# Products of zeros between the waits of a cross attention, and another instruction order in the stages behind it

**Profile.** The page is one execution under the profiler, slowest core; times in us unless marked ns, Lnnn a source line. Parts: engine busy times, 40 slices in busy tenths (PEclk is TensorE's granted clock), DMA queues, the critical chain, the costliest instruction groups (busy, mean ns, idle before and its releaser), DMA issues.

```text
span 285.9 us, 11555 instructions; the slowest of 8 cores (280.4 to 285.9 us)
## 1 busy us (share of the span) xinstructions
PE 245.3 (86%) x4969; PEld 154.2 (54%) x4993; DVE 202.5 (71%) x440; ACT 187.6 (66%) x380; POOL 145.4 (51%) x127
## 2 busy tenths in 40 slices
PE   6657897998799999977997799898798899989794
PEld 2535441256686466563573656646366474646673
DVE  1488636799675976967949778687686869659823
ACT  1464542785558868757678576975669677795285
POOL 4240151899925650883916919088190734647100
PEclk9595586899859999999999999999799999999998
DMA  6998000000600023060031600416003100220000
GB/s 150 337 271 272 19 0 3 1 2 5 218 8 2 2 76 80 5 222 2 3 100 55 225 2 17 116 27 222 2 23 105 33 3 6 73 79 2 5 5 14
DMA packets 14097, 19.97 MB, mean 70 GB/s; under 512 B 1696, under 2 KB 10464, under 8 KB 13920
## 3 DMA queue, kind: packets, MB, share of 16 engines
q1 hardware_dynamic: 13760, 19.07, 21.5%
q10 hardware_dynamic: 288, 0.17, 0.3%
HBM read 19.14 MB, written 0.10 MB: 67 GB/s over the span
## 4 chain that ended last, share of the span: by engine, by line
PE 57%; DVE 20%; ACT 12%; issue 6%; DMA 2%; POOL 0%; ACTq 0%; DVEq 0%; POOLq 0%
PE ps L798 15%; PE ps L816 6%; PE ps L890 6%; PE ps L872 6%; PE ps L926 5%; PE ps L844 3%; PE ps L746 3%; DVE xmax L1227 3%; DVE by_sin L1343 3%; PE ps L948 2%; PE ps L721 2%; DMA in_a<-pack_a 2%; DVE ffn_in L1414 2%; ACT raw L1065 2%; ACT L1160 2%
## 5 line engine op out<-in xcount | busy, mean ns | idle before, releaser
L609 POOL TENSOR_TENSOR by_cos<-raw,rot_cos 128x512 f32<-128x512 f32 x41 | 52.1, 1282 | 51.3 <-ACT raw L1065 51.3
L798 PE MATMUL ps<-w_qkv,xs 128*32 128x512 f32 (+1 forms) x656 | 66.9, 518 | 8.2 <-DVE by_sin L1343 3.8
L618 POOL TENSOR_TENSOR by_sin<-by_sin,by_cos 128x512 f32<-128x512 f32 x41 | 51.8, 1280 | 0.6
L1065 ACT COPY raw<-ps 128x512 f32<-128x512 f32 x41 | 23.9, 583 | 18.5 <-PE ps L798 18.2
L798 PEld LDWEIGHTS ps<-w_qkv,xs 128*32 128x32 f32 x656 | 17.5, 111 | 32.5 <-issue 15.4
L1343 DVE TENSOR_TENSOR by_sin<-ps,rot_sin 128x512 f32<-128x512 f32 x41 | 27.8, 682 | 9.4 <-ACT raw L1065 9.1
L624 POOL TENSOR_TENSOR raw<-raw,rinv_high 128x384 f32<-128x384 f32 (+2 forms) x13 | 10.8, 830 | 45.6 <-DVE ps L1377 45.6
L1104 ACT COPY qkT<-ps 128x512 f32<-128x512 f32 x41 | 23.5, 584 | 11.0 <-PE ps L816 10.8
L1352 DVE SCALAR_TENSOR_TENSOR by_sin<-ps,by_sin 128x512 f32<-128x512 f32 x41 | 27.1, 686 | 4.7 <-POOL by_sin L618 2.3
L816 PE MATMUL ps<-in_a,by_sin 128*128 128x128 f32 x164 | 24.8, 283 | 3.3 <-ACT qkT L1104 2.0
L1331 DVE TENSOR_REDUCE ps<-squares 128x8 f32<-128x512 f32 x41 | 26.5, 681 | 0.2 <-ACT squares L1085 0.2
(11 more groups left out here) (131 smaller groups left out, 420.5 us busy)
## 6 DMA issues: line engine op xcount, KB each, us to landing
w_qkv<-Wqkv SPq DMA_DIRECT2D x18, 512.0 KB, 6.9
w_o<-Wo SPq DMA_DIRECT2D x6, 512.0 KB, 4.3
in_c<-pack_c SPq DMA_DIRECT2D x1, 2048.0 KB, 14.8
w<-W SPq DMA_DIRECT2D x6, 341.0 KB, 3.0
w<-W SPq DMA_DIRECT2D x6, 192.0 KB, 3.2
in_w<-pack_w SPq DMA_DIRECT2D x1, 384.0 KB, 9.0
in_a<-pack_a SPq DMA_DIRECT2D x1, 320.0 KB, 5.8
in_w<-pack_w SPq DMA_DIRECT2D x1, 256.0 KB, 8.4
```

Source lines behind the costliest of these rows:

```text
L609: nc.gpsimd.tensor_tensor(by_cos[:, slot].rearrange("p (k h d) -> p k h d", k=2, d=HDIM), raw[:, slot].rearrange("p (k h d) -> p k h d", k ...
L618: nc.gpsimd.tensor_tensor(by_sin[:, slot], by_sin[:, slot], by_cos[:, slot], ALU.add).then_inc(rot_done.sem, 1)
L798: mm = nc.tensor.matmul(ps[WIN * q:WIN * q + WIN, FILL[n % 2], width * i:width * i + width], xs[:, WIN * slot:WIN * slot + WIN], weights[: ...
L1065: nc.scalar.copy(raw[:, FILLED[at][part], :], ps[:, bank, :]).then_inc(raw_copied.sem, 1)
```

**Starting point.**

| | before |
|---|---|
| time, median of 2 | 286.21 us (286.16 to 286.26) |
| the profiled execution | 288.03 us, span of its slowest core 285.9 us |
| spans of the 8 cores | 280.4 to 285.9 us |
| mean granted TensorE clock of a core | 0.92 (slowest core) to 0.94 |
| PE busy | 245.3 us (86%) |
| DVE busy | 202.5 us (71%) |
| ACT busy | 187.6 us (66%) |
| POOL busy | 145.4 us (51%) |
| chain that ended last | PE 57%, DVE 20%, ACT 12%, issue 6% |

**Computes.**

```python
x = x + tanh(g_xattn) * cross_attention(layernorm(x), ctx, ctx, mask)
y = layernorm(x)
for i in range(6):
    y = attn_layer(shift_tokens(y), Wqkv[i], q_scale[i], k_scale[i], Wo[i]) + y
    y = ffn_layer(shift_tokens(y), ln_g[i], ln_b[i], W1[i], b1[i], W2[i], b2[i]) + y
return x + tanh(g_ffn) * y

def local_attention(q, k, v):      # w = 32; keys of the own window and of the one before
    sim = einsum('bhwie,bhwje->bhwij', bq, look(bk)) * 8.0
    attn = softmax(where(mask, -inf, sim))
    return einsum('bhwij,bhwje->bhwie', attn, look(bv))
...
def ffn_layer(x, g, bln, W1, b1, W2, b2):
    a, gate = split((layernorm(x) * g + bln) @ W1 + b1)
    return a * gelu(gate) @ W2 + b2
```

**Patch.**

- `CROSS_ZEROS` puts 33 matmuls of zeros (128x512, bf16) into the cross attention, each group of them ahead of a wait of TensorE or inside one, in a bank that the next matmul overwrites. In `turn_maxima` the wait for `xneg_done` moves behind the other waits and the zeros.
- `WARM_UPS`, the matmuls of zeros ahead of everything, go from 10 to 14.
- All entries of `STARTS` and `WHEN` are others: another order of the local stages on every engine.
- `ZEROS` of the local stages has 127 matmuls in place of 81, at other places; `SPACERS` has 74 1x1 matmuls in place of 155.

```diff
--- before.py
+++ after.py
@@ -42,9 +42,11 @@
 NCH = len(CHUNKS)
 CARRY = 2 * WIN
 STORED = SEQ - CARRY
-WARM_UPS, WARM_WIDTH = 10, 512
+WARM_UPS, WARM_WIDTH = 14, 512
 
 ZEROS_FIRST = 3
+CROSS_ZEROS = {"turn_x": 3, "queries": 1, ("s", 2): 3, ("max", 0): 6, ("t", 0): 2, ("max", 1): 2, ("t", 2): 3, ("max",
+               2): 3, ("t", 4): 2, ("t", 5): 1, ("max", 3): 3, ("t", 6): 2, ("t", 7): 2}
 
 A_X, A_C, A_ID, A_END = 0, TILES * DIM, 2 * TILES * DIM, 2 * TILES * DIM + P
 B_WQ, B_WK = 0, GROUPS * P
@@ -82,17 +84,21 @@
 
 
 
-ZEROS = {("fill", (0, 0), 1): 1, ("fill", (0, 1), 1): 2, ("fill", (0, 1), 2): 2, ("fill", (0, 1), 3): 2,
-         ("fill", (1, 1), 2): 6, ("fill", (1, 1), 7): 1, ("fill", (1, 2), 3): 5, ("fill", (1, 2), 4): 1,
-         ("fill", (2, 1), 2): 1, ("fill", (2, 2), 3): 1, ("fill", (3, 1), 0): 5, ("fill", (3, 1), 4): 1,
-         ("fill", (3, 2), 0): 4, ("fill", (3, 2), 3): 2, ("fill", (4, 1), 0): 1, ("fill", (4, 2), 0): 3,
-         ("fill", (5, 1), 0): 5, ("turn_qk", (3, 1), 1): 1, ("turn_qk", (3, 2), 1): 1, ("turn_qk", (4, 2), 0): 1,
-         ("turn_qk", (4, 2), 2): 1, ("turn_qk", (5, 2), 0): 1, ("turn_qk", (5, 2), 1): 2, ("turn_qk", (5, 2), 2): 6,
-         ("scores", (5, 1), 0): 2, ("values", (1, 1), 0): 1, ("values", (1, 2), 0): 2, ("values", (2, 2), 0): 1,
-         ("values", (4, 2), 0): 2, ("values", (5, 1), 0): 6, ("centre", (0, 0), 0): 1, ("centre", (3, 1), 0): 1,
-         ("variance", (0, 0), 0): 1, ("variance", (1, 1), 0): 1, ("variance", (2, 1), 0): 2, ("down", (0, 1), 0): 2,
-         ("down", (1, 2), 0): 1, ("down", (5, 1), 0): 2}
-SPACERS = dict(zip(SEQUENCE, [31, 12, 14, 0, 0, 19, 14, 21, 23, 13, 3, 5, 0]))
+ZEROS = {("fill", (0, 0), 0): 1, ("fill", (0, 2), 0): 2, ("fill", (0, 2), 2): 2, ("fill", (0, 2), 4): 1,
+         ("fill", (1, 1), 2): 1, ("fill", (1, 1), 6): 3, ("fill", (1, 2), 0): 3, ("fill", (1, 2), 1): 4,
+         ("fill", (1, 2), 2): 8, ("fill", (1, 2), 4): 1, ("fill", (2, 1), 0): 4, ("fill", (2, 1), 1): 1,
+         ("fill", (2, 2), 3): 2, ("fill", (3, 1), 0): 5, ("fill", (3, 1), 3): 1, ("fill", (3, 2), 2): 2,
+         ("fill", (3, 2), 3): 8, ("fill", (4, 1), 0): 4, ("fill", (4, 1), 1): 1, ("fill", (4, 1), 4): 3,
+         ("fill", (4, 2), 0): 2, ("fill", (4, 2), 3): 1, ("fill", (4, 2), 4): 1, ("fill", (5, 2), 2): 1,
+         ("fill", (5, 2), 4): 2, ("turn_qk", (0, 1), 0): 1, ("turn_qk", (0, 1), 1): 1, ("turn_qk", (0, 1), 2): 1,
+         ("turn_qk", (1, 2), 2): 1, ("turn_qk", (2, 1), 2): 1, ("turn_qk", (2, 1), 3): 1, ("turn_qk", (2, 2), 0): 2,
+         ("turn_qk", (2, 2), 1): 1, ("turn_qk", (3, 2), 0): 1, ("turn_qk", (3, 2), 2): 1, ("turn_qk", (4, 2), 0): 3,
+         ("turn_qk", (4, 2), 1): 1, ("turn_qk", (4, 2), 2): 1, ("scores", (3, 1), 0): 1, ("scores", (4, 2), 0): 1,
+         ("values", (0, 2), 0): 3, ("values", (1, 2), 0): 2, ("values", (2, 2), 0): 2, ("values", (4, 2), 0): 2,
+         ("values", (5, 1), 0): 8, ("centre", (0, 0), 0): 5, ("centre", (2, 2), 0): 1, ("centre", (3, 2), 0): 1,
+         ("variance", (0, 0), 0): 1, ("variance", (0, 2), 0): 3, ("variance", (2, 2), 0): 1, ("variance", (4, 2), 0):
+         2, ("variance", (5, 2), 0): 2, ("gate", (5, 1), 0): 4, ("down", (4, 1), 0): 7, ("down", (5, 2), 0): 1}
+SPACERS = dict(zip(SEQUENCE, [0, 0, 0, 0, 0, 26, 3, 19, 25, 0, 0, 1, 0]))
 
 
...
-STARTS = {(0, 0): 0.2, (0, 1): 2.675, (0, 2): 10.265, (1, 1): 32.354, (1, 2): 58.398, (2, 1): 75.758, (2, 2): 94.073,
-          (3, 1): 111.894, (3, 2): 127.979, (4, 1): 144.381, (4, 2): 160.588, (5, 1): 176.825, (5, 2): 190.272}
+STARTS = {(0, 0): 0.216, (0, 1): 2.691, (0, 2): 8.99, (1, 1): 33.239, (1, 2): 61.602, (2, 1): 79.564, (2, 2): 96.419,
+          (3, 1): 116.577, (3, 2): 131.822, (4, 1): 149.654, (4, 2): 166.815, (5, 1): 184.157, (5, 2): 197.458}
 WHEN = {
-    "fill": [[0, 1.072, 8.047], [0, 1.728, 3.031, 4.716, 14.662], [0, 0.856, 3.974, 7.502, 12.455],
-             [0, 0.856, 9.075, 9.931, 12.467, 13.323, 16.277, 25.536], [0, 2.792, 3.703, 1.936, 6.979],
-             [0, 0.856, 2.73, 5.374, 3.586, 8.289], [0, 0.856, 4.747, 2.98, 3.836], [0, 0.856, 3.005, 4.754, 7.608],
-             [0, 2.475, 3.331, 1.288, 5.814], [0, 0.856, 2.475, 4.958, 7.424], [0, 0.856, 3.86, 4.716, 7.182],
...
+    "fill": [[0, 0.856, 12.042], [0, 1.255, 4.286, 2.984, 9.137], [0, 8.168, 9.456, 18.737, 22.199],
+             [0, 0.857, 6.912, 7.768, 9.658, 13.655, 15.159, 21.164], [0, 1.72, 4.304, -1.504, 7.326],
+             [0, 1.072, 2.475, 4.004, 7.021, 11.351], [0, 5.904, 6.76, 2.928, 3.784], [0, 0.856, 3.037, 5.003, 5.859],
+             [0, 3.44, 4.783, 2.584, 7.266], [0, 1.072, 2.475, 4.958, 8.072], [0, 0.856, 2.475, 5.235, 16.83],
+             [0, 0.856, 3.771, 8.101, 8.957], [0, 0.856, 2.691, 5.187, 8.68]],
...
+    "values": [[19.226, 19.781], [22.26, 22.993], [36.417, 37.151], [33.663, 34.558], [23.496, 24.229],
+             [24.611, 25.344], [22.442, 24.191], [21.024, 21.757], [21.303, 22.036], [20.693, 21.427],
+             [19.626, 20.36], [27.186, 27.92], [17.8, 19.716]],
...
+    "down": [[28.807], [35.092], [49.729], [44.557], [33.365], [35.282], [34.024], [31.425], [33.236], [33.124],
+             [28.968], [39.078], [28.969]],
...
+    "tables": [[], [12.778, 25.521], [], [-1.481, 3.003], [], [-6.818, -5.047], [], [-7.576, -5.805], [],
+             [-7.579, -5.808], [], [], []],
...
@@ -629,6 +635,14 @@
         @block.tensor
         def _(pe):
 
+            def stay_warm(n, bank=FILL[0]):
+                for _ in range(n):
+                    nc.tensor.matmul(ps[:, bank, :], still[:, 0:P], still[:], start=True, stop=True, skip_group_check=True)
+
+            def cross_zeros(at, bank):
+
+                stay_warm(CROSS_ZEROS.get(at, 0), bank)
+
             pe.wait_ge(zeros_set, 1)
             for _ in range(WARM_UPS):
                 nc.tensor.matmul(ps[:, 0, 0:WARM_WIDTH], still[:, 0:P], still[:, 0:WARM_WIDTH], start=True, stop=True)
@@ -638,10 +652,12 @@
             for t in range(TILES):
                 mm = nc.tensor.transpose(ps[:, 1, tile_cols(t)], in_a[:, A_C + DIM * t:A_C + DIM * t + DIM], ident)
             mm.then_inc(cT_mm, 1)
+            cross_zeros("turn_x", K_BANKS[-1])
             pe.wait_ge(xn_done, TILES)
             for t in range(TILES):
                 mm = nc.tensor.transpose(ps[:, 0, tile_cols(t)], x_normed[:, t, :], ident)
             mm.then_inc(xnT_mm, 1)
+            cross_zeros("queries", K_BANKS[-1])
             pe.wait_ge(w_q_loaded, 16)
             pe.wait_ge(xnT_out, 1)
             for m in range(GROUPS):
@@ -672,6 +688,7 @@
                 m, j = divmod(i, 2)
                 if i == 0:
                     pe.wait_ge(xq_out, GROUPS)
+                cross_zeros(("s", i), xbank("s", i))
                 pe.wait_ge(xk_out, 2 if i == 1 else m + 1)
                 bank_free_for("s", i)
                 for t in range(TILES):
@@ -686,6 +703,7 @@
 
                 m, j = divmod(i, 2)
                 bank_free_for("t", i)
+                cross_zeros(("t", i), xbank("t", i))
                 pe.wait_ge(xmax_in, m + 1)
                 for k in range(TILES):
                     for e in range(2):
@@ -697,13 +715,14 @@
 
             def turn_maxima(m):
 
-                pe.wait_ge(xneg_done, m + 1)
                 if m == 0:
                     pe.wait_ge(xk_out, 3)
                 if m == 1:
                     pe.wait_ge(xv_out, 1)
                 if m >= 2:
                     pe.wait_ge(xmax_in, m - 1)
+                cross_zeros(("max", m), TAIL[m % 2])
+                pe.wait_ge(xneg_done, m + 1)
                 for t in range(TILES):
                     turn = nc.tensor.transpose(ps[:, TAIL[m % 2], tile_cols(t)], neg_max[:, m, t, :], ident)
                 turn.then_inc(xmaxT_mm, 1)
@@ -740,10 +759,6 @@
                 pe.wait_ge(xattT_out, t + 1)
                 nc.tensor.matmul(ps[:, TAIL[t], P:2 * P], x_attT[:, t, :], in_w[:, B_WXO:B_WXO + DIM], start=True, stop=True)\
                     .then_inc(xy_mm, 1)
-
-            def stay_warm(n, bank=FILL[0]):
-                for _ in range(n):
-                    nc.tensor.matmul(ps[:, bank, :], still[:, 0:P], still[:], start=True, stop=True, skip_group_check=True)
 
             def zeros(name, at, part, bank):
 
```

More of the change, by code:

```diff
@@ L166 @@
-    "square_sums": [[3.468, 5.426], [4.14, 6.572, 7.164], [18.101, 18.693, 19.285],
[3 rows of a table removed]
-    "unit": [[7.837, 8.442], [8.406, 9.187, 11.832], [20.527, 21.463, 22.068],
[3 rows of a table removed]
-    "turn_qk": [[9.043, 9.48], [10.542, 10.979, 12.577], [21.272, 23.941, 24.378],
[3 rows of a table removed]
-    "copy_qkT": [[9.734, 10.694], [11.233, 12.206, 13.268], [21.963, 24.98, 26.384],
[3 rows of a table removed]
[L182 to L196, removed]
-             [17.379], [24.564], [16.446]],
-    "weigh_high": [[17.768], [20.683], [31.78], [29.44], [22.813], [22.897], [18.783], [17.169], [17.486], [17.291],
-             [17.291], [24.476], [16.358]],
@@ L200 @@
```

(147 more changed lines are left out.)

**After the run.** New time over old: 1.0058, so slower.

| | before | after |
|---|---|---|
| time, median | 286.39 us (16 runs) | 288.21 us (17 runs) |
| ratio to before | | 1.0058, 95% interval 1.0035 to 1.0081 |
| the profiled execution | 288.03 us | 286.53 us |
| span of its slowest core | 285.9 us | 284.5 us |
| mean granted clock of a core | 0.92 to 0.94 | 0.98 to 1.00 |

The change made the kernel 0.6% slower, though TensorE now has its full clock nearly everywhere. The two profiled executions stand the other way round (288.03 and 286.53 us), each at an edge of its kernel's runs, so the size is taken from the runs and only the places from the traces. In some executions the cores of one die have a lower granted clock than the others and the time is longer; the ratios leave these executions out and the medians do not, so differences between kernels are taken from the ratios.

What follows compares the result with a forecast made beforehand. The prediction took TensorE to bound the kernel where the change acts, with its clock the open question. From 286.2 us it took 3 us for cross attention and 1.5 us for local stages: 281.7 us, range 275 to 289.5.

Steps and rivals of the forecast that it cites:

- That the clock could be held: Cross attention and local stages: zeros hold up TensorE's clock, granted at 0.57 from 30 to 40 us, 0.68 from 80 to 90.
- Cross attention, 3 us less: Cross attention: net of 4 us gained by a higher clock and 1 us taken back for zeros.
- a gain of 4 us: Cross attention, 25 to 46 us: about 13 us of chain matmuls, most at low clock, get 4 us shorter.
- a price of 1 us for zeros that outlast their wait: Cross attention: the 33 zeros stand in waits; 1 us taken back for those that outlast theirs.
- the last value products: Cross attention: their 2.18 us was cited as an example of chain matmuls, most of them at the low clock.
- Local stages, 1.5 us less: Local stages: net of 3 us gained by clock and removed spacers against 1.5 us for added zeros.
- the price of the added products of zeros: Local stages: 46 more zeros add 9.6 us of TensorE work, mostly in idle time; a fifth, 1.5 us, delays real work.
- The price of one product: Local stages: 0.21 us per matmul of zeros, from 17.5 us busy for 84 of them.
- The gain from the clock in the local stages, 3 us with the spacers: Local stages, 70 to 90 us: low clock costs 4 to 5 us; half kept, 3 us less with removed spacers.
- 0.84 us for removed spacers: Local stages at 81 us: 0.84 us of spacers on the chain go away, counted in the 3 us gain.
- the 2.2 us set against the products: Local stages: 81 fewer spacers give back 2.2 us of TensorE work, at 0.84/31 us each.
- The strongest way to the other side: Engines no fuller, 7.4 us of filler on a TensorE with little idle time after 50 us: 292 us; slower by over 2%, 0.16.

**Why the prediction was wrong.**

- **That the clock could be held: right, and better than forecast.** Of the low clock in the cross attention and around 80 us nothing is left on the slowest core; a core's mean clock rose from 0.92 to 0.94 before to 0.98 to 1.00.
- **Cross attention, 3 us less: the net was right, in part by luck.** The first transpose behind it starts 3.2 us earlier (45.5 to 42.3 us). With only this part of the change, and later TensorE instructions at their old numbers, the kernel took 283.95 us, 1.3% or 3.8 us less. Both terms of the net were too small, a gain of 4 us and a price of 1 us for zeros that outlast their wait: on the slowest core the chain up to this transpose holds 18.3 us of TensorE before and 12.5 us after, and 2.8 us of the latter are zeros. Another 2 us moved to GpSimd and VectorE. One row was misread on the way: the last value products were taken for slow matmuls, but took 2.18 us before and after. The mean clock of 0.57 over ten microseconds hid that the clock rose at about 38 us.
- **Local stages, 1.5 us less: this step failed.** Dividing the two ratios, 1.0058 / 0.987 = 1.019, the new local tables cost 5.4 us, give or take 1.7. The term that was mis-sized is the price of the added products of zeros, put at 1.5 us because four fifths were taken to lie in idle time. Compared with the kernel that has the same cross attention and the old local tables, the products take 13 us more of TensorE and its idle time shrinks by 0 to 2 us; the rest of its work gets 9 to 10 us shorter, 1.3 us of it by 49 fewer spacers and much of the remainder with the clock (0.96 to 0.99 on the slowest cores). The added products mostly stood in line with the work: products of zeros are 10% of the chain, 6% in the kernel with the old local tables and the new cross attention. With the 127 local products all shrunk to 1x1, TensorE was idle for 14 us more, so of their 37 us about two fifths fill idle time, not four fifths.
- **The price of one product: too low.** 0.21 us was 17.5 us of busy time over 84 products, of which 24 had no matmul record. With all records it is 0.29 us (47.8 us over 163).
- **The gain from the clock in the local stages, 3 us with the spacers: not the weak point.** The same comparison has 9 to 10 us less of other work, though not all of that is shown to be the clock's.
- **0.84 us for removed spacers: counted twice, and it missed what spacers also do.** The 0.84 us stand in the gain of 3 us and again in the 2.2 us set against the products, which changes the sum little. They also set what stands where a block begins: TensorE's instructions come in blocks of 256, and TensorE can stand idle ahead of the first of one. With 32 more spacers in the kernel before, and nothing else changed, it took 311.59 us, 8.2% more. In the changed kernel the boundaries still fall well: TensorE is idle for 2.5 to 4.1 us there in all, and for 2.1 to 5.0 us in the kernel before.
- **The strongest way to the other side was named rightly**, filler on a TensorE with little idle time, but the likeliest case was set against it. Its time of 292 us was too high.

The main cause of the outcome: two parts that nearly cancel. The zeros in the cross attention, with the four more warm-ups and the moved wait, gave 3.8 us, shown by running them alone. The new local tables took 5.4 us back: the added products of zeros cost about as much TensorE time as the better clock returned, and there was little clock left to buy. With every local product made 1x1, the old order measured 1.0074 and the new one 1.0105, so 81 products gain 2.0% in the old order, and 127 gain 0.5% in the new, which isn't clear of the noise. A core's clock is 0.96 to 0.98 with the old products and 0.98 to 1.00 with the new.

How much of the 5.4 us is the products' and how much the order's isn't settled. For the products speaks the balance above, and the old order with the new products and spacers: it took 297.66 us, 1.035, where the old order with the old ones had 0.987, and TensorE's idle time at block boundaries was about 1 us more. This also shows that the same products cost far more in an order that they weren't made for. Against it stands that the two orders without products are known only to 1%, and that the new order with exactly 81 products in fitting places was not tried; an order that needs more products to keep its clock would look the same in these runs.

**What to carry to other kernels.**

Work of no use that keeps TensorE's clock up costs whatever part of it doesn't lie in idle time, and pays by the clock that it brings back. So take both from traces of the kernel with full products and with 1x1 ones, and stop adding when the clock is nearly full. When a variant adds or removes TensorE instructions, keep the numbers of all later ones (trade 1x1 for full products, or take as many spacers away) or the comparison measures block boundaries too. A stretch's mean clock is too coarse to say which matmul ran slow: compare the same line at two places.

**What the runs showed of the hardware.**

- TensorE instructions come in blocks of 256, and the first of a block was up to 5.0 us late. With 32 spacers more (64 instructions) most such stalls stood in rows of score and value matmuls, in the output projection and in `fill`, and the kernel took 8.2% more; in the kernel before the same boundaries fell 64 instructions later in the program, often among the spacers ahead of `down`, and mostly cost under 0.5 us. Most boundaries show no stall of note in either. "Runtime: NRT & Kernel Launch" of the Trainium skill, section "Instruction fetch mechanics", calls the cost of crossing a boundary mostly hidden; that holds for most boundaries here, but in the shifted kernel they add up to 15 to 20 us.
- Taking out 15 matmuls of zeros, 3.5 us of the chain, made the changed kernel 1.5% slower with the later instructions moved (1.020 against 1.0058). Making them 1x1, with the numbers kept, gave 1.0014 (0.998 to 1.005), if anything faster. For how much of the first the boundaries stand is not settled: they idle about 3 us more there, and the clock is lower too.
